# First state's B spread through PSUM, and ScalarE's table loads placed by hand, in a fused selective scan, attention and mixture-of-experts kernel

## The edit

The B row of group A's first state no longer comes from the `bc` buffer: TensorE multiplies `xd` by a matrix whose columns are all the identity's column 96, which puts that row on all 128 partitions in PSUM bank 1, and the first `bx` reads it there. The buffer is still filled, and GpSimd reads C from it. On ScalarE a plan is made over its list of units: at each point where the loaded table set no longer holds the next function, a load is written right behind the last unit that used a function. One set with both Exp and Ln serves softplus and the decay that follows it; then a set with Exp and Tanh is loaded.

```diff
-        "A.conv B.conv A.tr A.z*3 B.tr A.xp A.dt*3 B.z A.sum_s B.z A.sum_s B.z A.sum_s*2 B.xp A.sum_s*2 B.dt*2 "
+        "A.conv B.conv A.tr A.z*3 B.tr A.xp A.dt*3 A.b0 B.z A.sum_s B.z A.sum_s B.z A.sum_s*2 B.xp A.sum_s*2 B.dt*2 "
...
+TABLES = {"exp_and_others": {"exp", "tanh"}, "natural_log_exp_and_others": {"exp", "ln"}, "silu_and_others": {"silu", "tanh"},
+          "gelu_and_others": {"gelu", "tanh"}}
+USES = {"z": {"tanh"}, "dtend": {"exp", "ln"}, "dec": {"exp"}, "gu": {"silu"}, "S2": {"exp"}, "m1": {"gelu"}, "gate": {"exp"},
+        "e1": {"gelu"}}
+
+
+def table_plan(order):
+
+    users = [i for i, (kind, _, _) in enumerate(order) if kind in USES]
+    after, fits, last = {}, {"exp_and_others"}, None
+    runs, at = [], None
+    for i in users:
+        now = {n for n in fits if USES[order[i][0]] <= TABLES[n]}
+        if not now:
+            runs.append((at, fits))
+            at, now = last, {n for n in TABLES if USES[order[i][0]] <= TABLES[n]}
+        fits, last = now, i
+    runs.append((at, fits))
+    for at, fits in runs[1:]:
+        after[at] = min(fits)
+    return after
...
+                elif kind == "b0":
+
+                    pe.wait_ge(e_xpj.sem, e_xpj.at(g))
+                    mm(P[:, bank, 0:N], ident[:, R:R + 1].to_broadcast([128, 128]), xd[g][:, :], start=True, stop=True
+                       ).then_inc(s_b0.sem, 1)
...
+            nc.scalar.preload_act_table_set("exp_and_others")
...
+            next_table = table_plan(ORDER[ACT_])
             for item in ORDER[ACT_]:
                 kind, g, k = item
+                spot = ORDER[ACT_].index(item)
+                if spot - 1 in next_table:
+                    nc.scalar.preload_act_table_set(next_table[spot - 1])
...
-                    dve.wait_ge(s_bc[j % NBC].sem, 16 * (j // NBC + 1))
                     if j:
+                        dve.wait_ge(s_bc[j % NBC].sem, 16 * (j // NBC + 1))
                         dve.wait_ge(s_h.sem, j)
-                    T.tensor_tensor(padded(bx_in_psum()),
-                                    toks(zu[g][:, :, :]), b_or_c(j, 0), ALU.mult).then_inc(s_bx.sem, 1)
+                        b_row = b_or_c(j, 0)
+                    else:
+                        dve.wait_ge(s_b0.sem, 1)
+                        b_row = tok(P[:, PLACES["b0", 0, 0][0], 0:N]).unsqueeze(1).to_broadcast([128, MD, GB, L])
+                    T.tensor_tensor(padded(bx_in_psum()), toks(zu[g][:, :, :]), b_row, ALU.mult).then_inc(s_bx.sem, 1)
...
                     pool.wait_ge(s_h.sem, j + 1)
+                    if j == 0:
+                        pool.wait_ge(s_bc[0].sem, 16)
```

More of the change, by code:

```diff
@@ L103, in in_order @@
     return units
-BANKS = {"conv": 1, "tr": 2, "z": 2, "xp": 1, "dt": 1, "sum_s": 2, "wout": 1, "gu": 2, "dn": 1, "qp": 1, "qk": 1, "v": 1,
+BANKS = {"conv": 1, "tr": 2, "z": 2, "xp": 1, "b0": 1, "dt": 1, "sum_s": 2, "wout": 1, "gu": 2, "dn": 1, "qp": 1, "qk": 1, "v": 1,
          "S": 2, "mt": 1, "pl": 2, "S2": 2, "ctx": 1, "sum": 1, "ow": 1, "m1": 1, "m2": 1, "gate": 1, "cbt": 1, "b2": 1,
@@ L122, in next @@
             return self.sums[g], []
+        if kind == "b0":
+            return BXB - 1, []
         ring = kind in ("sum_s", "gate", "cbt", "b2", "e1", "eo") or (kind == "tr" and k == 4)
@@ L132, in take @@
         bank, before = self.next(unit)
-        if kind == "sum_s" and k:
+        if kind == "b0" or (kind == "sum_s" and k):
             return bank, before
@@ L358, in early_fusion_program @@
         s_xpj, e_xpj = signal("xproj_done", 1), signal("xproj_evac", 1)
-        s_dtp = signal("dt_done", MD)
+        s_dtp, s_b0 = signal("dt_done", MD), signal("first_state_b_spread", 0)
         s_dtb = [signal(f"dt_biased_{g}", 0) for g in range(G)]
```

## The computation

```python
h = concat([patch_embed(x), txt], axis=1)          # 64 + 77 = 141 tokens of 192, per sample
h = h + mamba_block(layernorm(h))                  # rmsnorm, scan, residual, gated FFN with silu
h = h + attention_mlp_moe(layernorm(h))            # 12 heads, gelu MLP, 4 experts with the top 2 combined

def selective_scan(z, W_xproj, W_dt, b_dt, A_log, D_skip):       # z: 384 channels, 16 states
    dt_in, Bm, Cm = split(z @ W_xproj.T, [96, 112])
    dt = softplus(dt_in @ W_dt.T + b_dt)
    A_bar = exp(dt[..., None] * -exp(A_log))
    Bx = (dt * z)[..., None] * Bm[:, :, None, :]
    h = associative_scan(A_bar, Bx)                # h[l] = A_bar[l] * h[l-1] + Bx[l]
    return einsum(h, Cm) + D_skip * z
```

## Baseline

| | |
|---|---|
| median of 3 runs | 350.06 us (349.25 to 350.61) |
| the profiled execution's own time | 352.31 us |
| its span, slowest core (all cores) | 350.5 us (344.1 to 350.5) |
| granted TensorE clock, slowest core (all cores) | 0.925 (0.925 to 0.95) |
| busy: TensorE, VectorE, ScalarE, GpSimd | 299.2, 225.5, 180.6, 84.0 us |
| table loads on ScalarE | 19, 24.4 us |
| chain that ended last | PE 63%, DVE 22%, DMA 4%, issue 4%, ACT 3%, POOL 2% |

### Its profile

The page is one execution under the profiler, slowest core; times in us unless marked ns, Lnnn a source line. Parts: engine busy times, 40 slices in busy tenths (PEclk is TensorE's granted clock), DMA queues, the critical chain, the costliest instruction groups (busy, mean ns, idle before and its releaser), DMA issues.

```text
span 350.5 us, 4895 instructions; the slowest of 8 cores (344.1 to 350.5 us)
## 1 busy us (share of the span) xinstructions
PE 299.2 (85%) x1770; PEld 220.4 (63%) x1770; DVE 225.5 (64%) x394; ACT 180.6 (52%) x359; POOL 84.0 (24%) x71
## 2 busy tenths in 40 slices
PE   2694397653789989998899997999999999999996
PEld 2562264221346745556568674878778888789996
DVE  2545989999899999996753335871671053645651
ACT  1128456882557857415430637458843317764840
POOL 0170446653655855340201102000002020000000
PEclk9999589997899999999679999699999999888888
DMA  7912579631323260400000000011322000024200
GB/s 196 285 72 82 210 210 140 230 112 40 96 66 95 74 187 6 157 2 0 2 0 0 1 2 2 0 36 55 97 65 67 2 0 1 5 86 158 62 33 25
DMA packets 11587, 25.93 MB, mean 74 GB/s; under 512 B 1896, under 2 KB 4116, under 8 KB 11564
## 3 DMA queue, kind: packets, MB, share of 16 engines
q1 hardware_dynamic: 11352, 25.51, 25.9%
q10 hardware_dynamic: 212, 0.12, 0.1%
HBM read 25.12 MB, written 0.51 MB: 73 GB/s over the span
## 4 chain that ended last, share of the span: by engine, by line
PE 63%; DVE 22%; DMA 4%; issue 4%; ACT 3%; POOL 2%; SPq 1%; DVEq 0%; ACTq 0%; POOLq 0%
PE P L552 14%; DVE ring L1208 10%; PE P L622 6%; PE P L560 6%; PE P L561 5%; DVE P L1199 5%; PE P L768 3%; PE P L793 3%; PE P L792 3%; PE P L791 2%; DMA pT<-in_patches 2%; PE P L769 2%; PE P L770 2%; PE P L772 2%; PE P L771 2%
## 5 line engine op out<-in xcount | busy, mean ns | idle before, releaser
L622 PE MATMUL P<-ring,ident 128*128 128x462 f32 (+1 forms) x128 | 56.2, 569 | 22.7 <-POOL ring L1345 22.7
L1208 DVE TENSOR_TENSOR_SCAN ring<-abar,P 128x852 f32<-128x852 f32 x32 | 61.7, 1927 | 2.0 <-issue 1.2
L622 PEld LDWEIGHTS P<-ring,ident 128*128 128x128 f32 x128 | 23.6, 199 | 44.6 <-POOL ring L1345 31.3
L801 ACT ACTIVATE abar<-dt,negA 128x282 f32<-128x282 f32 x96 | 43.0, 520 | 10.1 <-DVE ring L1208 9.9
L801 ACT ACTIVATE ge<-P,vec 128x282 f32<-128x282 f32 x48 | 23.5, 498 | 41.1 <-PE P L772 40.9
L1345 POOL TENSOR_TENSOR ring<-ring,bc_early 128x846 f32<-128x846 f32 x16 | 29.3, 1829 | 31.8 <-DVE P L1199 31.8
L1345 POOL TENSOR_TENSOR ring<-ring,bc 128x846 f32<-128x846 f32 x16 | 29.3, 1834 | 28.5 <-DVE P L1199 26.4
L801 ACT ACT_TABLE_LOAD x19 | 24.4, 1283 | 8.2 <-DVE cxT L1277 4.6
L1320 POOL TENSOR_TENSOR sm<-sm,half 128x6 f32<-128x6 f32 (+1 forms) x8 | 9.5, 1187 | 70.6 <-DVE sm L1006 32.0
L552 PE MATMUL P<-ew,ge 128*128 128x192 f32 (+1 forms) x144 | 25.9, 331 | 0.0
L552 PEld LDWEIGHTS P<-ew,ge 128*128 128x128 f32 (+1 forms) x144 | 20.5, 162 | 3.9 <-issue 1.2
(11 more groups left out here) (198 smaller groups left out, 669.5 us busy)
## 6 DMA issues: line engine op xcount, KB each, us to landing
ew<-in_ew SPq DMA_DIRECT2D x6, 768.0 KB, 5.5
bc_early<-state_rows SPq DMA_DIRECT2D x16, 282.0 KB, 4.2
bc<-state_rows SPq DMA_DIRECT2D x16, 282.0 KB, 4.6
ew<-in_ew SPq DMA_DIRECT2D x6, 576.0 KB, 5.3
w_mw<-in_mw SPq DMA_DIRECT2D x1, 768.0 KB
pT<-in_cw SPq DMA_DIRECT2D x2, 288.0 KB, 3.7
w_mw<-in_mw SPq DMA_DIRECT2D x1, 576.0 KB
w_wgf<-in_wgf SPq DMA_DIRECT2D x1, 512.0 KB, 6.8
```

What stands on the lines that cost most here:

```text
L622: last = mm(P[:, bank + i, 0:MD * GB * (cols.stop - cols.start)], ident[:, :], h[:, :, cols], start=(k == 0), stop=(k == S - 1))
L801: return nc.scalar.activation(out_, in_, func, **kw)
L1208: T.tensor_tensor_scan(ring[:, j % NRING, :], abar[:, j % NABAR, :], bx_in_psum(), 0.0, ALU.mult, ALU.add).then_inc(s_h.sem, 1)
```

## Forecast, written ahead of the run

The prediction took the path to the first scan to bound the kernel where the change acts first. It summed 1.7 and 1.28 to 3.0 us saved, less a little, perhaps plus some tenths: 347.1 us, range 345.2 to 349.3.

## On the chip

Change in run time: -1.2%.

| | before | changed |
|---|---|---|
| median, first measurement (4 runs each) | 350.29 us (349.25 to 350.61) | 345.86 us (345.49 to 346.33) |
| ratio, 95% interval | | 0.9879 [0.9855, 0.9904] |
| the same two kernels once more, beside the experiments | 350.76 us | 347.98 us |
| ratio, 95% interval | | 0.9921 [0.9883, 0.9960] |
| profiled execution, its span | 352.31 us, 350.5 us | 346.33 us, 344.5 us |

In the second measurement and in the experiments, executions in which the cores of one die ran longer at a lower clock are left out of the medians and ratios.

What follows compares the result with a forecast made beforehand.

Steps and rivals of the forecast that it cites:

- The first product 1.7 us earlier: Front: with the transfer and softplus's table load off the path, VectorE's first product starts about 1.7 us earlier.
- The load ahead of hT and xd fits, and the second scan is not held: Front: the 1.28 us load fits ScalarE's 1.18 us idle to about 0.1; a late second transfer could eat part.
- 1.28 us from group B's silu load: Automatic load at 180.60 us, moved behind the last Exp of A's attention into idle time: 1.28 us less on the chain.
- Some tenths from other displaced loads: Other table loads moved: perhaps some tenths of a us more gain.
- An earlier start would be kept, unless the clock differs: From about 190 us TensorE is nearly full, clock 0.8 to 0.9 in the last fifth; an earlier start should be kept.
- A lower clock in the dense tail as the way to slower: Part of the strongest way to slower: a lower tail clock costs 3 us more, at 352 us; chance of slower 0.05.
- the forecast sum of 3.0: Whole kernel: 1.7 us at the front plus 1.28 from the later load, less a little, plus perhaps some tenths.

## Review

### Why the time fell by about what was forecast, though one term of the sum was wrong

The main cause: softplus lost the table load between its Exp and its Ln, 1.28 us, on the path to the first scan, and the B row through PSUM kept the other input of the same product, the transfer through DRAM, from taking its place. Each half alone brought no measured gain: 349.43 us with B through PSUM alone and 349.52 with the table loads alone, against 349.26 for the kernel before beside them. Both together gave 347.25 against the same 349.26 with the later loads left at their users, and 347.98 against 350.76 as the change has them, a ratio of 0.992 each time, and 0.988 in the first measurement. Point by point:

- **The first product 1.7 us earlier.** Mechanism right. The size was that of core 7, 1.69 us. On the typical core the transfer had landed in time and the gain is the 1.28 of the load alone (13.87 to 12.59 us from VectorE's first zu product); on the three cores where it had landed late (14.28 to 14.53) it is 1.7 to 1.9. What the transfer costs shows in the spread: with the table loads alone, the first product came between 12.59 and 16.63 us, the median core got 1.5 us shorter and the slowest none. The Trainium skill, "ScalarE: Activation LUTs", section "Table sets: the hidden batching unit", says that one set holds both exp and ln, so that the two need one load. The trace agrees: four activations in one run, 28.70 to 30.26 us, Exp and Ln, with no load between them.
- **The load ahead of hT and xd fits, and the second scan is not held.** Right on core 7: xd followed the third zu product by 2.26 us before and 2.25 after, and the second product, at 35.06 us, started behind the first scan without waiting for its transfer. In another profiled execution of the changed kernel one core of eight waited 0.41 us for it there.
- **1.28 us from group B's silu load.** This is the step that failed. It stood in the chain at 180.60 us, but TensorE worked in its shadow, on group B's second pair of gate and up products, until 182.6 us, and then waited only 0.24 us for the evacuation that the load had delayed. From the last attention context of group A to its gate's transposed rows, the early place of the loads brought 0.34 us against the kernel before, and 0.2 against the changed kernel with the later loads back at their users. Timeline of the kernel before, core 7, around that wait:

```profile
182.12 0.64 PE L561 MATMUL P<-hT,w_wup 128*128 128x282 f32 x2
...
182.34 0.45 DVE L1237 TENSOR_TENSOR gf<-gf,P 128x282 f32<-128x282 f32 x1 [1.80 <-ACT gf L801]
...
182.84 0.74 PE L560 MATMUL P<-hT,w_wgf 128*128 128x282 f32 x2
```

  A row in the chain gives the length of a piece, not what is gained without it; that is bounded by the slack of the next queue beside it. The forecast also read the chain as holding one later load. It holds a second of 1.28 us, at 247.84, which stands directly behind the last function before it and is still in the chain after, at 245.64.
- **Some tenths from other displaced loads.** Wrong in sign: the gelu load behind group B's last Exp delayed a copy that TensorE waited for, 0.3 us. With the later loads at their users the ratio was 0.9916, with all of them early 0.9921.
- **An earlier start would be kept, unless the clock differs.** The forecast thought only of the last fifth. After TensorE's idle wait for the first scans, 8.07 us before and 6.42 after on core 7, it runs at 1.2 GHz: before for 10.2 us on four cores and 6.7 on four, after for 6.7 on all eight. Where it lasted 10.2 us it covered group B's second z and gate products, and VectorE stood still for 1.0 to 1.2 us ahead of the fifth scan; after, for at most 0.8. That is the 0.6 us that the typical core gained between the first product and the fifth scan. Little of it is kept, for there is a second such place at 97 to 122 us, and it costs 1.7 us. Before, the four cores with the stall had the full clock there and the four without had 3.5 us at 1.2 GHz; after, four cores have that (chain of core 7 below) and four do not, and these end some 1.3 us earlier (319.7 to 320.6 against 321.3 to 321.6, core 7 aside). From the first product to the 24th scan a core took 83.36 us before and 83.13 after, mean of 8 cores: of the 0.6 us, 0.2 is left. Matmuls with unread results that kept the clock up in the kernel before took the stall away and left the end where it was on the typical core (322.58 against 322.60 us), as the low clock came on six cores at the second place instead of four. What decides at which place a core pays isn't settled.
- **A lower clock in the dense tail as the way to slower.** It exists and costs 5.1 us on the cores that have it (42.4 us instead of 37.3 from the transposed rows of group B's gate to the last sum), but it came to both kernels. A short form of it came too: core 7 after had a granted clock of 0.86 from 306 to 318 us, which is 3.4 us at 1.2 GHz, and lost 1.7 us by it.

So on the typical core of the profiled executions the gain at the last sum is 1.6 us, and it is nearly all the first product: 1.3 there, 0.2 of clock, and nothing net from the later loads, where 1.28 was forecast. Over the repeated runs the median core is 2.1 us shorter and the time, which is the slowest core's, 2.8. That the forecast sum of 3.0 lies between the measured 2.8 and 4.4 is therefore in part luck: at the first product a core on which the transfer lands late gains more than the typical one, and where the rest of the slowest core's gain comes from isn't shown.

Where core 7 gave some of it back, chain of the kernel before:

```profile
105.78 1.71 PE P L622 x4
107.48 0.48 PE P L560 x2
107.96 0.48 PE P L561 x2
```

and of the kernel after:

```profile
102.19 2.77 PE P L652 x4
104.96 0.94 PE P L585 x2
105.90 0.62 PE P L586 x2
```

It reached these sums 3.59 us earlier than the kernel before (0.57 of it the earlier start of the front) and left the two pairs behind them 1.9 us earlier: 1.06 us were lost in the four matmuls of the sums and 0.60 in the pairs, to the stretch at 1.2 GHz.

### What to carry to other kernels

When an operation waits for two inputs that end within half a microsecond of each other, price the pair, and look at each input's spread over all cores, not at one: where the slowest core sets the time, a transfer that is in time on the typical core can still own the result. Take a table load out of a chain where the functions can share a set; move one early only if nothing table-free stands between its new place and its user. Before pricing a row of the chain at its full length, look for the engine that would take over the moment the row is gone.

### What the runs showed of the hardware

- A table load takes 1.28 us in the trace and the next activation starts 0.01 us behind it (load 29.73 to 31.01, Ln at 31.02); what was saved by the one load taken off the path to the first product was 1.28. The Trainium skill, "ScalarE activation tables: per-element evaluation and per-set limits", section "What a function is on this engine", puts two sets one load of 1283 ns apart; the trace agrees (1283 ns, mean of 17).
- TensorE at 1.2 GHz after idling reaches other engines: matmuls of 0.47 us a pair took 0.94, and a scan on VectorE, four steps away, came 1.2 us later. The Trainium skill, "TensorE: Matmul & The Clock Gate", Part 1, section "What's actually happening", has the same two levels, cold and warm; these traces agree with them. With unread matmuls in the idle time of the kernel before, five of eight cores had the full clock from 32 to 60 us, two had 3.4 us at 1.2 GHz and one 5.6.
- A stretch at 1.2 GHz can come back at another place: in the kernel before, the four cores with the shorter one at 34 to 50 us (granted clock 0.79 instead of 0.68) were the four with one at 97 to 122 us, where it cost 1.7 us (9.2 us from the 22nd to the 24th scan instead of 7.6).
- In some executions one pair of cores runs the dense last 50 us at 0.81 of full clock, while the other six, with the same work, run at 1.00. It cost 5.1 us. The Trainium skill, "TensorE: Matmul & The Clock Gate", Part 1, section "Seeing it yourself", names a limiter at 13/16 of the clock for dense matmuls on several cores of a die, which takes the whole die. The level agrees (0.81); the reach does not, as in both profiled executions that show it only two cores of a die's four had it, and the measurement decides.
- The same transfer, 282 KB spread from DRAM over all partitions, was issued 8.4 us behind the first zu product on all eight cores of the profiled execution before and landed between 12.4 and 14.4 us behind it.
- A product that reads its broadcast row from PSUM instead of SBUF took 1.04 us against 1.05.
